# Start-up of a fused transformer kernel: pixel positions earlier, half of a weight split later, and the zero fill behind the first text rows

## The chip, the cores and the metric

The program runs on one core of one Trainium2 chip. The metric is the device time of one execution in microseconds (us). The engines are PE (TensorE), DVE (VectorE), ACT (ScalarE), POOL (GpSimd) and SP (SyncE, which here only issues transfers). Each runs its own list of instructions in order, and they meet through semaphores.

## The reference, cut to what matters

Thirty-two samples of 384 tokens of width 192 are built from image pixels and text, sent through two attention layers and two mixture-of-experts layers:

```python
gathered = x[:, :, curve[:, 1], curve[:, 0]]                    # 256 pixels of 3 channels a sample
img = jnp.einsum('bcn,ec->bne', gathered, proj_w) + proj_b
txt = segm_table[segment_label] + pos + token_table[tokens]      # 128 text rows a sample
h = jnp.concatenate([img, txt], axis=1)
h = h + attention_0(layernorm(h))        # 12 heads of 16, 32 latent tokens
h = h + moe_0(layernorm(h))              # 5 experts, each: silu(x @ gate) * (x @ up) @ down
h = h + attention_1(layernorm(h))        # 6 heads of 32, causal, low rank
h = h + moe_1(layernorm(h))              # 8 experts of fixed capacity, rows gathered by index
```

## The kernel before

`token_stages` does all but the last layer, `expert_stage` the last one. `token_stages` has two blocks. All engines meet at a barrier at the end of each.

The **set-up block** loads constants and weights and prepares tiles. SP issues 31 loads in the order of the list `loads` (L388), all counted by one semaphore, `loaded`. Entries 0 to 4 are the constants `cst`, the set-up constants (they lie in `rope_a`), the pixel curve `curve_i` and the token and segment numbers `ids_i`. Then SP waits until `split_weights(0)` is done and issues the three loads of the up weights into the same scratch, `raw`, which is the space of the tiles `probs` and `hid` (L391). DVE first clears tiles (L431 to L442), waits for all 31 loads, and then works down a list: identity matrices (L445 to L447), `split_weights(0)` (L423 to L428: each gate weight as a rounded part and the rest), a long cast and masks (L450 to L454), the pixel positions `pix_i` (L455 to L465), the transposed patches (L469), and `split_weights(1)` on the up weights. POOL waits for `pix_i` and gathers the pixels (L407). PE transposes them (L477), and DVE copies the result.

The **body** holds everything for the 32 samples. They are staged as a pipeline of four streams w, x, y, z (embedding, first attention, first experts, second attention) whose order is a string written out by hand (`ORDER`). Step r works on stream w of sample r, x of sample r-1, and so on, so the first steps, 0 to 2, hold only part of the work. At its start SP issues 29 transfers that fill the expert rows in DRAM, `xs_dram`, with zeros (L575). POOL starts step 0 with `own_proj` (L599) and two gathers of text rows, `tokrow` and `segrow` (L602, L605), and adds them once they have landed (L610, L613). DVE then takes statistics (L1038). In stream x, DVE's unit `values(2)` (L1089 to L1095) waits for `vrstd`, a power that POOL takes (L662). The fill has to be complete before POOL's first scatter of rows (L671, which waits on `zeroed`).

DVE's two waits for loads in the set-up block:

```python
dve.wait_ge(set_v, n)
dve.wait_ge(loaded, 16 * len(loads))
...
dve.wait_ge(ups_loaded, 48)
split_weights(1)
```

Of the kernel before, what the change touches and what calls it, by code (L numbers as in the profile page):

```python
# [5 lines left out]
F32 = mybir.dt.float32  # L6
# [4 lines left out]
ALU = mybir.AluOpType  # L11
# [3 lines left out]
P = 128  # L15
# [9 lines left out]
VOCAB, NSEG, IMG = 8000, 3, 128  # L25
# [15 lines left out]
D2 = D - P  # L41
# [172 lines left out]
def token_stages(nc, consts, img, txt, seg, curve, projw, projb, tok_table, seg_table, wqkv,  # L214
# [5 lines left out]
    with ctx:  # L220
# [6 lines left out]
        def sem(name):  # L227
            return ctx.enter_context(nc.semaphore(name))
# [110 lines left out]
        def c(name, inner=None):  # L339
# [12 lines left out]
        ffn_split = sem("ffn_split")  # L352
        zero_ready = sem("zero_ready")

        n_zero = NROWS // (P * 8)
        halves = lambda ap: ap.rearrange("(k p) n -> p k n", p=KH)
# [24 lines left out]
          + [(proj[i * B:(i + 1) * B, :], row(projw[i:i + 1, :], B)) for i in range(3)]  # L381

        with nc.Block() as block:
            @block.sync
            def _(sp):
                sp.wait_ge(set_p, 4)
                for dst, src in loads:
                    sp.dma_start(dst, src).then_inc(loaded, 16)  # L388
                sp.wait_ge(ffn_split, 4)
                for dst, rows, src in ffn_rows:  # L390
                    sp.dma_start(dst[rows, 0:n_gate].rearrange("p (e i) -> p e i", e=E0),  # L391
                                 up_w[:, src, :].rearrange("e p i -> p e i")).then_inc(ups_loaded, 16)
# [20 lines left out]
            def _(dve):  # L413
# [6 lines left out]

                def split_weights(n):
                    cols, width = ffn_cols[n], ffn_cols[n].stop - ffn_cols[n].start
                    dve.tensor_copy(w_ffn[:, 0, cols], raw[0][:, 0:width]).then_inc(ffn_split, 1)  # L423
                    dve.tensor_copy(w_ffn[:, 2, cols], raw[1][:, 0:width]).then_inc(ffn_split, 1)
                    dve.wait_ge(ffn_split, 4 * n + 2)
                    dve.tensor_tensor(w_ffn[:, 1, cols], raw[0][:, 0:width], w_ffn[:, 0, cols].bitcast(F32),
                                      ALU.subtract).then_inc(ffn_split, 1)
                    dve.tensor_tensor(w_ffn[D2:P, 2, cols], raw[1][D2:P, 0:width],  # L428
                                      w_ffn[D2:P, 2, cols].bitcast(F32), ALU.subtract).then_inc(ffn_split, 1)

                nc.vector.memset(zeros[:], 0.0).then_inc(zero_ready, 1)  # L431
                dve.wait_ge(zero_ready, 1)
                chain(dve.memset(onesb[:], 1.0))
                for i in range(2):
                    chain(dve.tensor_copy(parts[i][:].rearrange("p s (a n) -> p (s a) n", n=P),
                                          zeros[:, :, 0:P].to_broadcast([P, 12, P])))
                    for tile_of in neg_max[i]:
# [5 lines left out]
                dve.wait_ge(set_v, n)  # L443
                dve.wait_ge(loaded, 16 * len(loads))
                chain(dve.tensor_copy(ident[:], setup_cst[:, _COLS["ident"]]))  # L445
                chain(dve.tensor_copy(identb[:], setup_cst[:, _COLS["ident"]]))
                chain(dve.tensor_copy(identr[:], setup_cst[:, _COLS["ident"]]))  # L447
                split_weights(0)
                row = SHIFT_ROW[1]
# [4 lines left out]
                chain(dve.tensor_copy(before[:], setup_cst[:, _COLS["before"]]))  # L454
                chain(dve.tensor_copy(drop[:], c("drop", 2)))  # L455

                chain(dve.tensor_scalar(curve_f[:], curve_i[:], 0.0, float(IMG - 1), ALU.max, ALU.min))
                chain(dve.tensor_scalar(ids_f[:, 0, :], ids_i[:, 0, :], 0.0, float(VOCAB - 1), ALU.max, ALU.min))
                chain(dve.tensor_scalar(ids_f[:, 1, :], ids_i[:, 1, :], 0.0, float(NSEG - 1), ALU.max, ALU.min))
                dve.wait_ge(set_v, n)  # L460
                chain(dve.tensor_copy(ids_i[:], ids_f[:]))
                chain(dve.scalar_tensor_tensor(pix_f[:], curve_f[:, :, 1], float(IMG), curve_f[:, :, 0],
                                               ALU.mult, ALU.add))
                dve.wait_ge(set_v, n)
                dve.tensor_copy(pix_i[:], pix_f[:]).then_inc(pix_ready, 1)  # L465
                dve.wait_ge(patch_tr, 2)
                dve.wait_ge(set_p, 8)
                for t in range(2):
                    chain(dve.tensor_copy(patches_t[0:3 * B, t, :], bank_v[t][0:3 * B, 0:P]))  # L469
                dve.wait_ge(ups_loaded, 48)  # L470
                split_weights(1)

# [38 lines left out]
        def body(active, image_w, image_z, fill=()):  # L511
# [58 lines left out]
            with nc.Block(no_gpsimd_drain=True) as block:  # L570

                @block.sync
                def _(sp):
                    for n in fill:
                        sp.dma_start(xs_dram[n * 8 * P:(n + 1) * 8 * P, :].rearrange("(p r) d -> p r d", r=8),  # L575
                                     zeros[:].to_broadcast([P, 8, DX])).then_inc(zeroed, 16)
# [203 lines left out]
                def _(pe):  # L780
# [100 lines left out]
                    for r, what, *at in order:  # L881
# [95 lines left out]
                        elif what == "ffn":  # L977
                            e, m = at
                            for name, fill, full in (("gate", fill_a, a_full), ("up", fill_v, v_full)):
                                bank = fill(name, e, m)  # L980
# [36 lines left out]
                def _(dve):  # L1017
# [49 lines left out]
                    def values(n):  # L1067
# [13 lines left out]
                        elif n == 1:  # L1081
# [4 lines left out]
                                              ).then_inc(vvar_ready, 1)  # L1086
                        else:
                            dve.wait_ge(vrstd_ready, nth["x"][r] + 1)
                            step(dve.tensor_tensor(  # L1089
# [565 lines left out]
```

## Time and profile before

| | us |
|---|---|
| median of 3 runs | 4603.84 |
| the three runs | 4586.52, 4603.84, 4605.22 |
| the profiled execution, its own time | 4596.28 |
| its span, first to last instruction | 4594.5 |
| start of the body | 42.5 |
| last fill transfer issued | 160.7 |
| first scatter of expert rows issued | 339.2 |

The profile is of one execution. Its span is 1.8 us less than its own time. Shares are of the span: PE is busy 93% of it, DVE 62%, ACT 49%, POOL 51%. Start times in the rows count from the first instruction. In a row of the timeline the bracket says how long the engine had been idle before it and what ended the wait.

### The profile page before, as it was taken

Reading aid. Unit: us, or ns where it says so; the run is one execution under the profiler, and the core shown is the slowest. Engines: PE = TensorE matmul, PEld = TensorE weight load, DVE = VectorE, ACT = ScalarE, POOL = GpSimd, SP = SyncE. Lnnn points to the kernel's source line nnn. Section 1 sums busy time; section 2 is a strip of 40 time slices with the busy share of each in tenths; the row PEclk is TensorE's granted clock in tenths of the full one; section 3 lists DMA queues with packets and bytes.
Section 4 is the critical chain, followed back from the end, with each engine's and each line's share of the span. In section 5 each row is a group of like instructions: output and inputs, shape, how many; then the busy total and the mean of one; then the engine's idle time right before and its main releaser. Section 6 shows DMA issues by size and latency. Waiting matters only on the chain. (4 is left out here: it accounts for less than half of the span.)

```text
span 4594.5 us, 77772 instructions
## 1 busy us (share of the span) xinstructions
PE 4277.7 (93%) x26706; PEld 3303.2 (72%) x26706; DVE 2864.9 (62%) x8055; ACT 2257.5 (49%) x5154; POOL 2361.8 (51%) x2439
## 2 busy tenths in 40 slices
PE   2799999999999999999999999999999699999999
PEld 1566666766666666666666667666666489999999
DVE  4476777777777767676767677676775333333333
ACT  1455555555555555555555555555554233333333
POOL 2345555555555555555555555555553245555555
PEclk8799999999999999999999999999999799999999
DMA  8500000000000000000000000000000022222221
GB/s 161 93 8 10 16 9 12 9 12 10 11 11 11 11 11 13 8 13 10 15 11 13 9 12 9 12 9 12 11 9 9 16 70 48 64 74 64 72 63 21
DMA packets 158998, 122.08 MB, mean 27 GB/s; under 512 B 63807, under 2 KB 150358, under 8 KB 158614
## 3 DMA queue, kind: packets, MB, share of 16 engines
q1 hardware_dynamic: 123990, 80.19, 8.1%
q0 software_dynamic: 34624, 36.92, 3.1%
q8 instruction: 223, 3.65, 0.3%
q14 instruction: 161, 1.32, 0.1%
HBM read 76.75 MB, written 74.58 MB: 33 GB/s over the span
## 5 line engine op out<-in xcount | busy, mean ns | idle before, releaser
L760 ACT ACTIVATE probs<-bank_a 128x384 f32<-128x384 f32 (+2 forms) x1728 | 692.0, 453 | 671.0 <-PE bank_a L857 425.8
L1104 DVE TENSOR_REDUCE neg_max<-bank_v 128x1 f32<-128x352 f32 (+3 forms) x1728 | 777.2, 491 | 198.2 <-PE bank_v L832 107.0
L652 POOL TENSOR_SCALAR gate_tanh<-gate_tanh 128x384 f32<-128x384 f32 x320 | 382.2, 1195 | 679.9 <-ACT gate_tanh L777 677.1
L832 PE MATMUL bank_v<-heads_t 50*128 50x352 f32 (+4 forms) x1728 | 402.0, 401 | 77.3 <-DVE neg_max L1104 55.0
L875 PE MATMUL bank_o<-probs,v 128*32 128x384 f32 (+3 forms) x3456 | 441.6, 481 | 4.0 <-ACT sums_t L765 0.3
L832 PEld LDWEIGHTS bank_v<-heads_t 50*128 50x128 f32 (+1 forms) x1728 | 215.1, 194 | 301.3 <-DVE neg_max L1104 142.7
L857 PE MATMUL bank_a<-heads_t 50*128 50x384 f32 (+3 forms) x1728 | 388.2, 386 | 45.3 <-ACT probs L760 38.7
L619 POOL TENSOR_TENSOR rstd<-ve,pow_half 128x3 f32<-128x3 f32 x128 | 113.8, 889 | 578.0 <-DVE ve L1043 576.0
L1406 POOL DMA_INDIRECT out_tokens<-res,token x232 | 230.9, 995 | 331.8 <-DVE res L1592 281.8
L983 PE MATMUL bank_a<-ffn_x,w_ffn 128*128 128x384 f32 x1600 | 389.9, 377 | 0.0
L992 PE MATMUL bank_v<-w_down,hid 128*128 128x192 f32 x1920 | 365.2, 342 | 3.1 <-DVE h_y L1260 1.4
L983 PE MATMUL bank_v<-ffn_x,w_ffn 128*128 128x384 f32 x1600 | 355.7, 355 | 0.0
L654 POOL TENSOR_TENSOR hid<-gate_tanh,hid 128x384 f32<-128x384 f32 x320 | 331.4, 1036 | 33.0 <-DVE hid L1249 7.3
L749 ACT ACTIVATE heads_t<-bank_a 1x384 fp32r<-1x384 f32 x576 | 277.5, 482 | 136.3 <-PE bank_a L845 128.6
L992 PEld LDWEIGHTS bank_v<-w_down,hid 128*128 128x128 f32 x1920 | 318.9, 196 | 35.2 <-issue 31.2
L1585 DVE TENSOR_TENSOR e_hid<-e_bank_v,gated 128x384 f32<-128x384 f32 (+1 forms) x320 | 173.4, 544 | 263.2 <-PE e_bank_v L1471 261.2
L857 PEld LDWEIGHTS bank_a<-heads_t 50*128 50x128 f32 (+1 forms) x1728 | 211.8, 192 | 173.5 <-ACT probs L760 113.5
L1471 PE MATMUL e_bank_a<-split_t,w_in 128*128 128x384 f32 (+1 forms) x1600 | 332.5, 338 | 2.7 <-DVE split_t L1540 2.7
L1249 DVE TENSOR_TENSOR hid<-bank_v,half_gate 128x384 f32<-128x384 f32 x320 | 177.4, 554 | 240.5 <-PE bank_v L983 197.4
L1471 PE MATMUL e_bank_v<-split_t,w_in 128*128 128x384 f32 (+1 forms) x1600 | 325.3, 333 | 0.0
L1442 PE MATMUL e_bank_a<-w_out,e_hid 128*128 128x192 f32 x1856 | 314.8, 326 | 0.5 <-DVE e_hid L1585 0.5
L983 PEld LDWEIGHTS bank_a<-ffn_x,w_ffn 128*128 128x128 f32 x1600 | 286.0, 203 | 39.0 <-issue 24.2
(227 smaller groups left out, 8934.2 us busy)
## 6 DMA issues: line engine op xcount, KB each, us to landing
xs_dram<-zeros SPq DMA_DIRECT2D x29, 780.0 KB, 19.4
rows<-xs_dram SPq DMA_DIRECT2D x232, 96.0 KB
out_tokens<-h_z SPq DMA_DIRECT2D x32, 288.0 KB, 2.3
rows<-xs_dram SPq DMA_DIRECT2D x232, 33.5 KB
raw<-in_w SPq DMA_DIRECT2D x8, 512.0 KB, 3.9
raw<-in_w SPq DMA_DIRECT2D x16, 256.0 KB, 5.2
sofar<-out_tokens,token POOLq DMA_INDIRECT x232
out_tokens<-res,token POOLq DMA_INDIRECT x232
```

What stands on the lines that cost most here:

```text
L652: step(pool.tensor_scalar(gate_tanh[:, m, :], gate_tanh[:, m, :], 1.0, None, ALU.add))
L654: pool.tensor_tensor(hid[:, e % 2, m, :], gate_tanh[:, m, :], hid[:, e % 2, m, :], ALU.mult).then_inc(hid_ready, 1)
L749: ins = act.activation(heads_t[k][to:to + 1, b, :], bank[at:at + 1, 0:T], ACT.Copy)
L760: act.activation(probs[:, n % NPROBS, i, lo:T], empty("score", k, g, kt, i)[:, lo:T], ACT.Exp, scale=DHS[k] ** -0.5).then_inc(a_free, 1)
L832: mm = pe.matmul(bank[:, 0:keys], heads_t[k][r:r + rows, b, tile[t]], heads_t[k][r:r + rows, 6 + b, 0:keys], start=True, stop=(k == 0))
L857: mm = pe.matmul(bank[:, lo:T], heads_t[k][at:at + rows, 6 + b, tile[kt]], heads_t[k][at:at + rows, b, lo:T], start=True, stop=(k == 0))
L875: mm = pe.matmul(bank_o[k][i * rows:(i + 1) * rows, lo:T], v[:, kt, PER_GROUP[k] * g + i, :], probs[:, probs_of[r, k, g, kt] % NPROBS, i, ...
L983: mm = pe.matmul(bank[:, 0:T], w_ffn[:, wb, first:first + P], ffn_x[:, xb, :], start=(n == 0), stop=(n == len(products) - 1))
L992: mm = pe.matmul(bank[:, 0:D], hid[:, e % 2, m, tile[t]], w_down[:, m, e, :], start=(m == 0), stop=(m == 1))
L1104: dve.tensor_reduce(neg_max[k][g % 2][:, t, at:at + 1], bank[:, 0:keys], AX.X, ALU.max, negate=True).then_inc(v_free, 1)
L1442: mm = pe.matmul(bank[:, 0:D], hid[:, ch % 2, m, t * P:(t + 1) * P], w_out[ch // NCHUNK % 2][:, m, :], start=(m == 0), stop=(m == NM - 1))
L1471: mm = pe.matmul(bank[:, 0:width], w[:, wb, at:at + P], x[:, xb, 0:width], start=(n == 0), stop=(n == 4))
```

## The change

It has four parts. Entries 0 to 4 of `loads` get a semaphore of their own, `first_loaded`, and DVE waits for them first and then works out the pixel positions (with `drop` and `ident`) before it clears its tiles. The wait for the other 26 loads stands behind the clearing. `split_weights(1)` leaves the set-up block: DVE does it in the body, in `values(2)` of the first step that has stream x, ahead of the wait for `vrstd`; PE waits for it once, before its first unit `ffn`. SP waits for both text gathers of step 0 before it issues the zero fill. The order of everything else is the same.

```diff
+        FIRST_LOADS = 5
...
+        def split_weights(dve, n):
+            cols, width = ffn_cols[n], ffn_cols[n].stop - ffn_cols[n].start
+            dve.tensor_copy(w_ffn[:, 0, cols], raw[0][:, 0:width]).then_inc(ffn_split, 1)
+            dve.tensor_copy(w_ffn[:, 2, cols], raw[1][:, 0:width]).then_inc(ffn_split, 1)
+            dve.wait_ge(ffn_split, 4 * n + 2)
+            dve.tensor_tensor(w_ffn[:, 1, cols], raw[0][:, 0:width], w_ffn[:, 0, cols].bitcast(F32),
+                              ALU.subtract).then_inc(ffn_split, 1)
+            dve.tensor_tensor(w_ffn[D2:P, 2, cols], raw[1][D2:P, 0:width],
+                              w_ffn[D2:P, 2, cols].bitcast(F32), ALU.subtract).then_inc(ffn_split, 1)
...
-                for dst, src in loads:
-                    sp.dma_start(dst, src).then_inc(loaded, 16)
+                for n, (dst, src) in enumerate(loads):
+                    sp.dma_start(dst, src).then_inc(first_loaded if n < FIRST_LOADS else loaded, 16)
...
+                dve.wait_ge(first_loaded, 16 * FIRST_LOADS)
+                chain(dve.tensor_copy(drop[:], c("drop", 2)))
+                chain(dve.tensor_copy(ident[:], setup_cst[:, _COLS["ident"]]))
...
+                dve.tensor_copy(pix_i[:], pix_f[:]).then_inc(pix_ready, 1)
                 nc.vector.memset(zeros[:], 0.0).then_inc(zero_ready, 1)
...
-                dve.wait_ge(loaded, 16 * len(loads))
-                chain(dve.tensor_copy(ident[:], setup_cst[:, _COLS["ident"]]))
+                dve.wait_ge(loaded, 16 * (len(loads) - FIRST_LOADS))
...
-                dve.wait_ge(ups_loaded, 48)
-                split_weights(1)
...
                 def _(sp):
+                    sp.wait_ge(rows_in, 32)
                     for n in fill:
...
                         elif what == "ffn":
                             e, m = at
+                            if at == [0, 0] and not nth["y"][r]:
+                                pe.wait_ge(ffn_split, 8)
...
                         else:
+                            if not nth["x"][r]:
+                                dve.wait_ge(ups_loaded, 48)
+                                split_weights(dve, 1)
                             dve.wait_ge(vrstd_ready, nth["x"][r] + 1)
```

DVE in the second half of the set-up block, before; `w_ffn` is the split weights, `pix_i` the pixel positions:

```order
L450 CAST heads_t<-onesb 1x2304
...
L455 COPY drop<-cst 128x6
L457 TENSOR_SCALAR curve_f<-curve_i 128x4
...
L465 CAST pix_i<-pix_f 128x2 [waits set_v]
L469 COPY patches_t<-bank_v 96x128 [waits set_p,patch_tr]
L469 COPY patches_t<-bank_v 96x128
L423 CAST w_ffn<-probs 128x1280 [waits ups_loaded]
L424 CAST w_ffn<-hid 128x1280
L426 TENSOR_TENSOR w_ffn<-probs,w_ffn 128x1280 [waits ffn_split]
L428 TENSOR_TENSOR w_ffn<-hid,w_ffn 64x1280
L383 UNCONDITIONAL_BRANCH
```

DVE at the start and at the end of the set-up block now:

```order
L434 COPY drop<-cst 128x6 [waits first_loaded]
L435 COPY ident<-rope_a 128x128
L436 TENSOR_SCALAR curve_f<-curve_i 128x4
...
L444 CAST pix_i<-pix_f 128x2 [waits set_v]
L445 MEMSET zeros 128x195
...
L459 CAST identb<-rope_a 128x128 [waits loaded,set_v]
...
L463 CAST heads_t<-onesb 1x2304
...
L471 COPY patches_t<-bank_v 96x128 [waits set_p,patch_tr]
L471 COPY patches_t<-bank_v 96x128
L395 UNCONDITIONAL_BRANCH
```

The positions moved from behind the long wait to the head of the list, in front of the clearing; the block now ends with the copies of the patches.

DVE in the body, at the first `values` units (`sums_t` holds centred values, `v` is their tile), before:

```order
L1085 TENSOR_SCALAR vvar<-vms 128x36 [waits dve_step]
L1215 CAST heads_t<-bank_v 128x4x128 [waits v_full]
L1089 TENSOR_TENSOR v<-sums_t,vrstd 128x36x16 [waits vrstd_ready]
L1092 TENSOR_TENSOR v<-v,lng 128x36x16 [waits dve_step]
L1095 TENSOR_TENSOR v<-v,lnb 128x36x16 [waits dve_step]
```

and now:

```order
L1088 TENSOR_SCALAR vvar<-vms 128x36 [waits dve_step]
L1221 CAST heads_t<-bank_v 128x4x128 [waits v_full]
L387 CAST w_ffn<-probs 128x1280 [waits ups_loaded]
L388 CAST w_ffn<-hid 128x1280
L390 TENSOR_TENSOR w_ffn<-probs,w_ffn 128x1280 [waits ffn_split]
L392 TENSOR_TENSOR w_ffn<-hid,w_ffn 64x1280
L1095 TENSOR_TENSOR v<-sums_t,vrstd 128x36x16 [waits vrstd_ready]
L1098 TENSOR_TENSOR v<-v,lng 128x36x16 [waits dve_step]
L1101 TENSOR_TENSOR v<-v,lnb 128x36x16 [waits dve_step]
```

The four instructions of the second split stand between the last cast of the attention blocks and the wait for `vrstd`.

## Rows read from the trace of the kernel before

**Rows 1.** The page: busy us, share of the span, instructions.

```profile
PE 4277.7 (93%) x26706; PEld 3303.2 (72%) x26706; DVE 2864.9 (62%) x8055; ACT 2257.5 (49%) x5154; POOL 2361.8 (51%) x2439
```

**Rows 2.** Timeline, 23 to 43 us: start, length, engine, line, instruction, idle before.

```profile
23.01 0.23 DVE L445 COPY ident<-rope_a 128x128 f32<-128x128 f32 x1 [13.58 <-DMA proj<-in_projw]
...
29.88 0.17 DVE L455 COPY drop<-cst 128x6 f32<-128x6 f32 x1
...
30.61 0.17 DVE L465 CAST pix_i<-pix_f 128x2 int32<-128x2 f32 x1
...
32.50 0.98 POOL L407 DMA_INDIRECT rope_b<-in_img,pix_i  x1 [0.30 <-issue]
...
37.24 0.48 DVE L469 COPY patches_t<-bank_v 96x128 f32<-96x128 f32 x2 [6.47 <-PE bank_v L477]
37.65 0.81 DVE L423 CAST w_ffn<-probs 128x1280 fp32r<-128x1280 f32 x1
...
40.76 1.49 DVE L428 TENSOR_TENSOR w_ffn<-hid,w_ffn 64x1280 fp32r<-64x1280 f32 x1
42.52 1.28 ACT L721 ACT_TABLE_LOAD   x1 [42.52 <-PEq L383]
```

**Rows 3.** Timeline, 0 to 10 us: DVE's two equal casts and a POOL memset.

```profile
1.23 3.29 DVE L435 CAST parts<-zeros 128x1536 fp32r<-128x1536 f32 x1
3.65 0.93 POOL L404 MEMSET pow_half<- 128x36 f32 x1
5.26 0.89 DVE L435 CAST parts<-zeros 128x1536 fp32r<-128x1536 f32 x1
```

**Rows 4.** Timeline of SP's queue; then the first 5 us by engine, clock, DMA.

```profile
3.37 0.43 SPq L388 DMA_DIRECT2D ids_i<-in_seg  x1
...
28.50 1.29 SPq L391 DMA_DIRECT2D hid<-in_up_w  x2
```

```profile
0.00:5.00 5.00, 0.00 (x0) 0.00 (x0) 4.01 (x5) 0.00 (x0) 4.05 (x13) 1.00 0.42 116
```

**Rows 5.** Timeline, POOL's text gather of step 0; landing times of the pixel gathers.

```profile
44.88 0.95 POOL L605 DMA_INDIRECT segrow<-in_seg_table,idx  x1 [0.31 <-issue]
56.14 0.59 POOL L610 TENSOR_TENSOR segrow<-segrow,cst 128x192 f32<-128x192 f32 x1 [10.30 <-DMA segrow<-in_seg_table,idx]
```

```profile
DMA to landing us min/median/max: 4.0/4.4/4.8
```

**Rows 6.** Landing times of the 32 `tokrow` gathers.

```profile
DMA to landing us min/median/max: 3.3/3.5/11.2
```

**Rows 7.** Timeline, 78 to 100 us: step 1 on POOL and DVE.

```profile
78.92 6.14 POOL L662 TENSOR_TENSOR vrstd<-vvar,pow_half 128x36 f32<-128x36 f32 x1 [1.08 <-DVE vvar L1085]
...
85.09 1.05 DVE L1089 TENSOR_TENSOR v<-sums_t,vrstd 128x576 f32<-128x576 f32 x1 [5.66 <-POOL vrstd L662]
...
98.26 0.58 POOL L610 TENSOR_TENSOR segrow<-segrow,cst 128x192 f32<-128x192 f32 x1 [9.13 <-DMA segrow<-in_seg_table,idx]
...
99.61 0.88 DVE L1038 BATCH_NORM_STATS2 st<-h_w 128x6 f32<-128x192 f32 x3 [3.31 <-POOL h_w L613]
```

**Rows 8.** Timeline, a later `vrstd` and DVE inside it.

```profile
273.26 6.13 POOL L662 TENSOR_TENSOR vrstd<-vvar,pow_half 128x36 f32<-128x36 f32 x1 [2.43 <-DVE vvar L1085]
...
277.22 0.21 DVE L1239 TENSOR_TENSOR ohw<-oh,wk 128x48 f32<-128x48 f32 x1
```

**Rows 9.** Stretches: PE, PEld, DVE, ACT, POOL busy (count), clock, DMA share, GB/s.

```profile
72.00:148.00 76.00, 46.90 (x209) 22.88 (x210) 29.10 (x66) 28.30 (x61) 18.98 (x20) 0.50 1.14 177
...
42.50:175.00 132.50, 78.84 (x336) 47.48 (x336) 50.60 (x134) 40.52 (x86) 40.17 (x51) 0.65 1.12 179
```

**Rows 10.** Stretches, L875 alone: PE busy, PEld busy, clock, DMA share, GB/s.

```profile
85.00:150.00 65.00, 13.34 (x72) 1.95 (x72) 0.50 1.14 178
200.00:265.00 65.00, 7.47 (x72) 1.52 (x72) 1.00 0.00 1
```

**Rows 11.** Timeline: POOL's first scatter of expert rows.

```profile
339.22 1.12 POOL L671 DMA_INDIRECT xs_dram<-xn_z,slot_i  x1 [0.87 <-DVE slot_i L1176]
```

More of the change, by code:

```diff
@@ L353, in token_stages @@
         zero_ready = sem("zero_ready")
+        first_loaded = sem("first_loaded")
+        FIRST_LOADS = 5
         n_zero = NROWS // (P * 8)
@@ L419, in chain @@
                     ins.then_inc(set_v, 1)
[L421 to L429, printed above, removed]
+                dve.wait_ge(first_loaded, 16 * FIRST_LOADS)
+                chain(dve.tensor_copy(drop[:], c("drop", 2)))
+                chain(dve.tensor_copy(ident[:], setup_cst[:, _COLS["ident"]]))
+                chain(dve.tensor_scalar(curve_f[:], curve_i[:], 0.0, float(IMG - 1), ALU.max, ALU.min))
+                chain(dve.tensor_scalar(ids_f[:, 0, :], ids_i[:, 0, :], 0.0, float(VOCAB - 1), ALU.max, ALU.min))
+                chain(dve.tensor_scalar(ids_f[:, 1, :], ids_i[:, 1, :], 0.0, float(NSEG - 1), ALU.max, ALU.min))
+                dve.wait_ge(set_v, n)
+                chain(dve.tensor_copy(ids_i[:], ids_f[:]))
+                chain(dve.scalar_tensor_tensor(pix_f[:], curve_f[:, :, 1], float(IMG), curve_f[:, :, 0],
+                                               ALU.mult, ALU.add))
+                dve.wait_ge(set_v, n)
+                dve.tensor_copy(pix_i[:], pix_f[:]).then_inc(pix_ready, 1)
                 nc.vector.memset(zeros[:], 0.0).then_inc(zero_ready, 1)
@@ L443, in _ @@
                 dve.wait_ge(set_v, n)
-                dve.wait_ge(loaded, 16 * len(loads))
-                chain(dve.tensor_copy(ident[:], setup_cst[:, _COLS["ident"]]))
+                dve.wait_ge(loaded, 16 * (len(loads) - FIRST_LOADS))
                 chain(dve.tensor_copy(identb[:], setup_cst[:, _COLS["ident"]]))
                 chain(dve.tensor_copy(identr[:], setup_cst[:, _COLS["ident"]]))
-                split_weights(0)
+                split_weights(dve, 0)
                 row = SHIFT_ROW[1]
@@ L454, in _ @@
                 chain(dve.tensor_copy(before[:], setup_cst[:, _COLS["before"]]))
[L455 to L465, printed above, removed]
                 dve.wait_ge(patch_tr, 2)
```

## The prediction

> **What bounds the kernel now.** I read the page first. PE is busy 93% of the span [rows 1], but the change touches only the first 100 us, where PE has nearly nothing to do, so that share says nothing of its worth. What counts there is a chain of waits that every later step hangs on, because after it the streams run on with no anchor in time. So I read the timeline of the set-up and of steps 0 and 1, asking at each barrier which engine comes last.
>
> In the set-up DVE comes last. It has 13.58 us of idle time until all loads are in at 23.0, works until `pix_i` at 30.8, idles 6.47 us while POOL gathers pixels and PE transposes them, copies the patches, splits the up weights, and ends at 42.25 (40.76 + 1.49). Everyone starts the body at 42.52 [rows 2]. In step 0 POOL issues its second text gather at 44.88 and gets it only at 56.14, 11.26 us after the issue, since the fill's transfers were put on the same DMA engines at 42.5 [rows 5]. The same kind of gather lands in 3.5 us at the median over the kernel [rows 6]. In step 1 DVE idles 5.66 us for POOL's `vrstd`, and then 3.31 us for text rows that again came late under the fill [rows 7].
>
> **The change part by part.**
>
> *Pixel positions early.* The first five loads are issued by 3.8 us, and by 5.0 us the DMA engines had moved 116 GB/s x 5 us = 580 KB [rows 4]. The five hold 581 KB by their shapes (284 + 262 + 2 + 16 + 16). They are the head of one queue, so I take them as landed at 6 to 7 us. The nine small instructions then need about 1.1 us: from `drop` at 29.88 to the end of `pix_i` at 30.78 is 0.90 [rows 2], and `ident` adds about 0.2. The pixel gathers go out near 8 and should be in by 15, transposed soon after. The clearing now follows the positions. It ended at 9.43 before (23.01 - 13.58) and began at 0.83, so 8.6 us; 2.4 of these were one cast that took 3.29 us beside POOL's memsets where its twin took 0.89 [rows 3]. Say 6.2 to 8.6 us behind 8, done by 17 at the latest. The remaining loads arrive at 22.9 as before, so all of it is hidden with 6 us to spare, and costs nothing. If that cover were gone, each us past 22.9 would cost a us.
>
> Behind 23.0 DVE's list loses four things: the positions (0.90), `ident` (0.14 of pitch), the idle time for the transposes (6.47), and the second split (42.25 - 37.65 = 4.60) [rows 2]. The sum is **12.1 us**, and DVE ends at 30.1. The next latest is SP: its last up load was issued by 29.8 (28.50 + 1.29) [rows 4], now 0.14 earlier. It doesn't bind, but nothing more can be gained there. The body starts at about 30.4.
>
> *Fill behind the first text rows.* Step 0's gathers now share the DMA engines only with the tail of the up loads. So did the pixel gathers before: issued at 32.50 three to four us behind the up loads, landed 4.0 to 4.8 us after issue [rows 2, 5]. The text gather goes out 2.36 us into the body, at 32.8, the same place relative to the up loads. Each of the two carries 98 KB by its shape in place of 49, at the 179 GB/s of this stretch [rows 9] about 0.3 us more. I take 4.7 in place of 11.26: **6.6 us**. The bounds are 3.3 us (the shortest `tokrow` gather), a gain of 8.0, and 4.8 + 0.6, a gain of 5.9. Add, statistics and the rest of step 0 follow at the same distances.
>
> The fill itself starts near 37.5 in place of 42.5 and takes 132.5 us [rows 9], so it ends near 170. The first scatter that needs it is issued at 339.2 [rows 11], now about 320. There are 150 us of slack, so the added wait of SP costs nothing. Step 1's text rows still travel under the fill and their wait of 3.31 us stays.
>
> *The second split in the body.* The up loads have landed some 25 us before it. DVE reaches it when the cast ahead of `v` ends, at 79.43 on the old scale, and stood idle to 85.09 [rows 7]. The split needs 4.60 us and ends at 84.03, inside POOL's 6.14 us of `vrstd`. Hence nothing, with 1.0 us to spare. Queued behind it are `v`, then the maxima that PE waits for. PE's single wait before its first `ffn` comes some 90 us later and is long satisfied.
>
> Whether POOL and DVE can run side by side here is the open point. Rows show both answers. Early on, the cast of 3.29 us ended 2.4 us late, about when POOL's row of memsets ended, and POOL's last memset, on 36 columns, took 0.93 us, ending with that cast [rows 3]: neither ran while the other did. But inside a later `vrstd` DVE's `ohw`, with both inputs in SBUF, took 0.21 us, its usual time, and so in 14 of 15 such cases [rows 8]. So this power doesn't keep DVE's two-input reads out. No row shows a DVE cast of SBUF data inside `vrstd`. Two bounds then: nothing, or the split is shut out until `vrstd` ends at 85.06. In that case DVE runs 4.6 us later, of which step 1's text wait (3.31) can absorb part, if POOL's own gather isn't delayed too: 1.3 to 4.6 us. I take nothing, since the nearest row for this very instruction is [rows 8], but keep both ends.
>
> The Trainium skill (SBUF — State Buffer, "Who interferes with whom") says that VectorE in a two-port copy mode and GpSimd take a shared port pair exclusively, for the whole instruction, whoever issues first. The memset rows agree with it, and the `ohw` row doesn't for reads. By it the two casts of the split would wait for the whole 6.14 us.
>
> **Sum.** 12.1 + 6.6 = 18.7 us. Against the profiled execution's own time that is 4596.3 - 18.7 = 4577.6; against the median 4603.8 - 18.7 = 4585.1. The profiled time is 7.6 us under the median of the runs, and the middle of the four times known (4586.5, 4596.3, 4603.8, 4605.2) is 4600.1. I go by that: 4600.1 - 18.7 = 4581.4, say **4582 us**.
>
> **The rivals.**
>
> *Split hidden* (my forecast, 0.50): gain 18.0 to 20.1, from the bounds above.
>
> *Split shut out by `vrstd`* (0.37): gain 18.7 less 1.3 to 4.6, so 14.1 to 17.4, 4583 to 4586 from 4600.1. For it speak the memset rows, against it `ohw`.
>
> *The first loads come late* (0.04): if `first_loaded` passed only with everything at 22.9, positions and clearing would stand in a row behind it, 1.1 + 6.2 us that the idle time hid, and the change would not do what it says. Set-up then ends near 37.6, a gain of about 5 + 6.6 = 11.6, 4588 us. Against it speaks the byte count at 5.0 us.
>
> *TensorE's clock comes out better* (0.06): the granted clock is 0.50, the 1.2 GHz level, from 72 to 148 [rows 9], where PE waits between short bursts. L875 took 13.34 us there and 7.47 at the 2.4 GHz level [rows 10]. If the shift let the clock rise there, all PE work of the stretch (46.9 us busy) at 7.47/13.34 would give back up to 20 us, of which I count half as on the chain: gain 29, 4571 us. Against it: the bursts keep their shape.
>
> *Slower* (0.03): the clock stays at 1.2 GHz when the dense work begins near 175. By [rows 10] work of 1 us takes 1.79 there. To undo 18.7 us and lose another 23, 53 us of busy time would have to run at the low level that now runs at the high one. The dense stretches are the same instructions, so I see no reason for it; it would end near 4625 us. The Trainium skill (TensorE: Matmul & The Clock Gate, "The HAM clock gate") says the level follows recent PE activity in a window that runs free of the program, which makes a shift of a few us at each change of level likely, in either direction, and no more.
>
> **How the numbers follow.** About 0.5% (23 us) is what a measurement of this kernel can tell from no change. My gain is 0.41%, just under. Taking 18.7 off the four times known and drawing medians of three gives 4577.6 or 4585.1 equally often, against 4603.8 that is 0.57% or 0.41%. So a true gain under the bound would read as faster in half of the cases: 0.50 x 0.5 from the hidden split, 0.37 x 0.3 from the shut-out one (4603.8 x 0.995 = 4580.8 is then reached only by its best), and 0.05 from the clock, together 0.41. Slower is the last rival and a bit of scatter, 0.04; the rest is same, 0.55. The range goes from the clock's case with a fast draw (4571 less 8) to the shut-out split with the largest loss on the slowest time (4605.2 - 14.1 = 4591) and the late loads on it (4593.6), with 7 us for a slow draw: 4563 to 4600.
>
> **What the changed profile would show.** `pix_i` ends near 8 us and the patch copies are DVE's last rows of the set-up, near 30, with no idle time before them. The body begins at 30.4 (29.5 to 31.5). POOL's `segrow` add starts near 37.5, with some 3.5 us of idle time before it; the first zero transfer is issued then. The split's first cast begins some 18.7 us before 79.4, near 60.7, and takes 0.8; if it takes 6 or starts only as `vrstd` ends, the shut-out rival holds. `v` then starts near 66.4 (hidden) or 70 to 71 (shut out). The first scatter comes near 320.5. I am wrong if the body starts after 33, if `segrow` lands later than 6 us after its issue, or if the first scatter has moved by less than 14 or more than 24 us.

## The result and the profile after

| | before | after |
|---|---|---|
| median (us), seven runs each | 4591.68 | 4572.65 |
| lowest to highest | 4586.52 to 4605.22 | 4569.41 to 4581.45 |
| span of the profiled execution | 4594.5 | 4570.9 |

The medians differ by 19.0 us, or 0.41%. The ratio as it was worked out over all the runs is 0.9957 (0.43%), with a 95% interval of 0.9945 to 0.9970, which is a gain of 14 to 25 us. So the changed kernel is faster: the interval is clear of 1, though the gain is inside the 0.5% that was to count as no change.

The page of the changed kernel, engine by engine (busy us, share of the span, instructions), answers to [rows 1]:

```profile
PE 4269.6 (93%) x26706; PEld 3292.7 (72%) x26706; DVE 2866.7 (63%) x8055; ACT 2259.7 (49%) x5154; POOL 2365.8 (52%) x2439
```

The counts are the same and the shares move by a point at most. A page can't show a change of this kind, the timeline does. Its rows for the changed kernel (start, length, engine, line, instruction, idle time before and what ended it), set-up first, then steps 0 and 1:

```profile
3.65 0.12 POOL L416 MEMSET pow_half<- 128x36 f32 x1
...
5.96 0.17 DVE L434 COPY drop<-cst 128x6 f32<-128x6 f32 x1 [5.96 <-DMA ids_i<-in_seg]
...
6.83 0.17 DVE L444 CAST pix_i<-pix_f 128x2 int32<-128x2 f32 x1
...
13.29 0.24 PEld L477 LDWEIGHTS bank_v<-ident,rope_b 128*96 128x96 f32 x2 [13.29 <-DMA rope_b<-in_img,pix_i]
...
23.08 0.23 DVE L459 CAST identb<-rope_a 128x128 bf16<-128x128 f32 x1 [9.76 <-DMA proj<-in_projw]
...
28.44 1.29 SPq L403 DMA_DIRECT2D hid<-in_up_w  x2
...
29.82 0.48 DVE L471 COPY patches_t<-bank_v 96x128 f32<-96x128 f32 x2
30.57 1.28 ACT L722 ACT_TABLE_LOAD   x1 [30.57 <-PEq L395]
...
32.93 0.95 POOL L606 DMA_INDIRECT segrow<-in_seg_table,idx  x1 [0.31 <-issue]
...
36.52 0.59 POOL L611 TENSOR_TENSOR segrow<-segrow,cst 128x192 f32<-128x192 f32 x1 [2.64 <-DMA segrow<-in_seg_table,idx]
...
58.48 6.14 POOL L663 TENSOR_TENSOR vrstd<-vvar,pow_half 128x36 f32<-128x36 f32 x1 [1.08 <-DVE vvar L1088]
58.92 0.82 DVE L387 CAST w_ffn<-probs 128x1280 fp32r<-128x1280 f32 x1
...
62.03 1.49 DVE L392 TENSOR_TENSOR w_ffn<-hid,w_ffn 64x1280 fp32r<-64x1280 f32 x1
...
64.66 1.05 DVE L1095 TENSOR_TENSOR v<-sums_t,vrstd 128x576 f32<-128x576 f32 x1 [1.14 <-POOL vrstd L663]
...
67.76 0.94 POOL L606 DMA_INDIRECT segrow<-in_seg_table,idx  x1 [0.31 <-issue]
...
79.27 0.58 POOL L611 TENSOR_TENSOR segrow<-segrow,cst 128x192 f32<-128x192 f32 x1 [10.56 <-DMA segrow<-in_seg_table,idx]
...
80.62 0.88 DVE L1041 BATCH_NORM_STATS2 st<-h_w 128x6 f32<-128x192 f32 x3 [4.73 <-POOL h_w L614]
...
318.79 1.12 POOL L672 DMA_INDIRECT xs_dram<-xn_z,slot_i  x1 [0.88 <-DVE slot_i L1182]
```

Read against [rows 2], [rows 5], [rows 7] and [rows 11], the same work starts earlier by the following:

| anchor | before | after | earlier by |
|---|---|---|---|
| body starts (ACT's table load) | 42.52 | 30.57 | 11.95 |
| step 0's `segrow` is added | 56.14 | 36.52 | 19.62 |
| `v` in step 1 | 85.09 | 64.66 | 20.43 |
| step 1's statistics | 99.61 | 80.62 | 18.99 |
| first scatter issued | 339.22 | 318.79 | 20.43 |
| end of the span | 4594.5 | 4570.9 | 23.6 |

The set-up gave 11.95 us and the text rows 7.67 more. From there to the first scatter the shift moves between 19.0 and 20.4. The last 3.2 us of the span's gain came behind the first scatter in this pair of executions, and the medians, with 19.0 us, don't show them.

### The profile page after: what moved, and what is told of

It reads as the page before. It is cut to its first block and busy times, and to the rows that moved or that the text cites. A ratio compares the mean times of both kernels' runs of the same rounds, so it can differ in the third digit from the quotient of the medians.

```text
span 4570.9 us, 77773 instructions
## 1 busy us (share of the span) xinstructions
PE 4269.6 (93%) x26706; PEld 3292.7 (72%) x26706; DVE 2866.7 (63%) x8055; ACT 2259.7 (49%) x5154; POOL 2365.8 (52%) x2439
```

## The experiments

Each is an edit of the changed kernel unless it says otherwise. The time at which all loads are in was 23.0 us in the executions before and after, and 25.0 to 26.0 in the later ones, whatever the edit. So the set-up is compared from that point: anchors are given in us after the first DVE instruction behind the load wait (23.01 before, 23.08 after). The last column is the time of the profiled execution itself. One such time can't tell a few us out of 4590 (seven times of the kernel before spread over 18.7 us), so the runs are judged by their anchors; only h and j were timed several times.

| run | body | `segrow` added | `v` | statistics, step 1 | first scatter | time |
|---|---|---|---|---|---|---|
| before | 19.51 | 33.13 | 62.08 | 76.60 | 316.21 | 4596.28 |
| after | 7.49 | 13.44 | 41.58 | 57.54 | 295.71 | 4572.65 |
| a_positions_only | 17.59 | 31.78 | 60.98 | 76.46 | 318.89 | 4601.54 |
| b_split_only | 14.60 | 29.16 | 58.02 | 72.26 | 310.74 | 4586.62 |
| c_fill_only | 19.28 | 25.22 | 53.47 | 69.80 | 307.71 | 4579.56 |
| d_no_fill_wait | 7.50 | 19.46 | 48.70 | 64.30 | 305.20 | 4589.37 |
| e_split_back | 17.45 | 23.40 | 52.33 | 67.83 | 310.02 | 4595.84 |
| f_all_loads_first | 14.87 | 20.82 | 48.98 | 64.70 | 302.97 | 4589.10 |
| g_split_twice | 7.49 | 13.43 | 46.15 | 60.39 | 300.07 | 4590.39 |
| i_casts_early | 7.30 | 13.37 | 42.51 | 58.30 | 296.77 | 4583.95 |
| h_fill_after_two | 7.49 | 13.46 | 41.61 | 52.75 | 293.96 | 4571.54 |
| j_both | 7.30 | 13.24 | 42.49 | 53.63 | 293.68 | 4570.72 |
| k_changed_again | 7.49 | 13.53 | 42.64 | 58.56 | 296.91 | 4572.98 |
| l_late_start | 10.36 | 16.33 | 44.59 | 60.55 | 298.82 | 4585.15 |

**Positions alone.** The other two parts are undone.

```diff
@@ set-up block, DVE, end
+                dve.wait_ge(ups_loaded, 48)
+                split_weights(dve, 1)
@@ body, SP
-                    sp.wait_ge(rows_in, 32)
@@ body, DVE and PE
-                            if not nth["x"][r]:
-                                dve.wait_ge(ups_loaded, 48)
-                                split_weights(dve, 1)
-                            if at == [0, 0] and not nth["y"][r]:
-                                pe.wait_ge(ffn_split, 8)
```

> The kernel before with only the positions worked out early (own semaphore for the first five loads); the second split still ends the set-up, the fill starts at once. My theory: the two set-up edits are not a sum of their own gains. The second split has to wait for the up loads, which can be issued only after the first split (28.0 us) and land near 35.5 us, so the split starts there and not at 30.3: body start 40.3 to 41.0 (42.5 before, 30.6 in the changed kernel), a gain of only about 2 us, first scatter of expert rows at 337 to 338 (339.2 before). Rival, gains by durations: the idle time of 6.47 us and 1.1 us of small work are gained, body start at 35.0, first scatter near 331.7.

The body came 17.59 after the loads, 1.92 earlier than before. The timeline of this run, the split's first cast:

```profile
37.79 0.83 DVE L387 CAST w_ffn<-probs 128x1280 fp32r<-128x1280 f32 x1 [5.49 <-DMA hid<-in_up_w]
```

The 6.47 us that DVE had stood idle for the patches is now 5.49 us of idle time for the up loads, which before had landed under it. The first scatter came at 343.98 us and not at 337 to 338. Of that the loads explain 2.1 us. The rest is behind the set-up: both text gathers took longer than before (11.84 and 11.03 us after their issue, before 11.26 and 10.07), which left 0.14 of the 1.92 us at step 1's statistics, and from there to the first scatter it took 242.43 us where the kernel before had 239.61, with the clock low for longer (below, with the run after two steps).

**Split alone.** Positions and fill as before.

```diff
@@ set-up block, DVE
-                dve.wait_ge(first_loaded, 16 * FIRST_LOADS)
...
-                dve.wait_ge(loaded, 16 * (len(loads) - FIRST_LOADS))
+                dve.wait_ge(loaded, 16 * len(loads))
@@ behind the masks, before the patches
+                dve.tensor_copy(pix_i[:], pix_f[:]).then_inc(pix_ready, 1)
@@ body, SP
-                    sp.wait_ge(rows_in, 32)
```

> The kernel before with only the second split moved into the body. My theory: the set-up still waits for the pixels and ends with the patch copies at 37.7 us, body start at 37.9, a gain of 4.6; the split hides inside POOL's vrstd, so the first scatter is at 334.6 (339.2 less 4.6). Together with the run of the positions alone this gives 4.6 + 2 = 6.6 us, while both together gave 11.9: the rest belongs to neither alone. Rival: the split in the body costs its 4.6 us after all, first scatter at 339.

The body came 4.91 us earlier. In the timeline of this run the split stands inside the power:

```profile
76.92 6.14 POOL L661 TENSOR_TENSOR vrstd<-vvar,pow_half 128x36 f32<-128x36 f32 x1 [1.08 <-DVE vvar L1086]
77.35 0.82 DVE L387 CAST w_ffn<-probs 128x1280 fp32r<-128x1280 f32 x1
78.08 0.82 DVE L388 CAST w_ffn<-hid 128x1280 fp32r<-128x1280 f32 x1
...
83.09 1.05 DVE L1093 TENSOR_TENSOR v<-sums_t,vrstd 128x576 f32<-128x576 f32 x1 [1.14 <-POOL vrstd L661]
```

Both casts keep their usual length while the power runs, and the power keeps its 6.14 us. The first scatter came 5.5 us earlier, so the split in the body cost nothing there. At the start of the body positions alone gave 1.92 and the split alone 4.91, 6.83 in sum. Together they gave 12.02. The other 5.2 us belong to neither: two waits of DVE, for the patches and for the up loads, covered each other, and only with both taken off the path does the time go.

**Fill alone.** Against the kernel before, one line.

```diff
                 def _(sp):
+                    sp.wait_ge(rows_in, 32)
```

> The kernel before with only the wait of SP for both text gathers of step 0 before the zero fill. My theory: body start stays at 42.5, segrow lands 3.6 us after its issue at 44.9, so POOL adds at 48.5 in place of 56.1, a gain of 7.6 us; in step 1 the text rows are still late and may take back up to 1.4 us; first scatter at 331.5 to 333. Rival: the fill's own start, later by 6 us, is felt somewhere, first scatter later than 335.

The timeline of this run, the gather of step 0:

```profile
46.69 0.95 POOL L606 DMA_INDIRECT segrow<-in_seg_table,idx  x1 [0.31 <-issue]
50.27 0.59 POOL L611 TENSOR_TENSOR segrow<-segrow,cst 128x192 f32<-128x192 f32 x1 [2.63 <-DMA segrow<-in_seg_table,idx]
```

It landed 3.58 us after its issue. `segrow` was added 7.9 us earlier, `v` came 8.6 and the first scatter 8.5 us earlier.

**No wait before the fill.** The reverse of the last: the changed kernel without that line.

```diff
-                    sp.wait_ge(rows_in, 32)
```

> The changed kernel without the wait of SP before the fill (both set-up edits kept). My theory: body start 30.6 as in the changed kernel, text rows of step 0 under the fill again, segrow added at about 44 (landing 11 us after issue) in place of 36.5, all later anchors 7.6 us later: v at 72.3, first scatter near 326.4. Rival, the up loads still in flight make it worse than before (fill, ups and gather share the engines): segrow later than 46.

The body came at 7.50 as after. The gather of step 0, in the timeline of this run:

```profile
34.86 0.95 POOL L605 DMA_INDIRECT segrow<-in_seg_table,idx  x1 [0.31 <-issue]
44.47 0.59 POOL L610 TENSOR_TENSOR segrow<-segrow,cst 128x192 f32<-128x192 f32 x1 [8.66 <-DMA segrow<-in_seg_table,idx]
```

It was added 9.61 us after its issue instead of 3.59: `segrow` was 6.0 us later, `v` 7.1 and the first scatter 9.5. I had expected 7.6. Of the 9.5 us, 2.7 lie between step 1's statistics and the first scatter (240.90 us in place of 238.17), where the clock was low for longer, and are not shown to be the fill's. How long a gather takes behind the fill isn't fixed: step 1's took from 9.78 us (split alone) to 11.88 us (fill alone) in the twelve profiles with the fill under it, step 0's from 9.61 us here to 12.20 (split alone), and no edit orders these values.

**Split back in the set-up**, everything else changed.

```diff
@@ set-up block, DVE, end
+                dve.wait_ge(ups_loaded, 48)
+                split_weights(dve, 1)
@@ body, DVE
-                                split_weights(dve, 1)
```

> The changed kernel with the second split put back at the end of the set-up (positions early and fill wait kept). Anchors counted from the first instruction of DVE after the wait for the loads, since that wait ends at 23.0 or 25.1 from one execution to the next: body start 19.5 before, 7.5 in the changed kernel, v 62.1 and 41.6. My theory: as with the positions alone, the split waits for the up loads; body start 17.6, then the text rows land 3.6 after issue, v at 53.5 less 1.9 = 51.7. Rival: moving the split is worth its own 4.6 us only, body start at 12.1, v at 46.2.

The timeline of this run:

```profile
37.89 0.83 DVE L387 CAST w_ffn<-probs 128x1280 fp32r<-128x1280 f32 x1 [5.36 <-DMA hid<-in_up_w]
```

The body came at 17.45, so moving the split is worth 9.96 us once the positions are early: 4.6 of work and 5.4 of wait. The fill's wait has no part in it, since the run of the positions alone, which lacks that wait, has its body at 17.59.

**One wait for all loads**, with the order of the changed kernel.

```diff
                 dve.wait_ge(first_loaded, 16 * FIRST_LOADS)
+                dve.wait_ge(loaded, 16 * (len(loads) - FIRST_LOADS))
```

> The changed kernel, but the positions wait for all 31 loads, so that positions and clearing of tiles both stand behind that wait. It measures what the semaphore of its own buys, the rival of late first loads in the prediction. My theory: 1.0 us of positions and 6.2 us of clearing are bare, body start 7.5 + 7.2 = 14.7 after the loads' end, v at 48.8; a pixel gather of 3.6 to 4.4 us is hidden behind the clearing. Rival: POOL's memsets no longer collide and the clearing hides in POOL's or SP's own work, body start under 12.

The body came at 14.87. The separate semaphore is worth 7.4 us, and this is what "the first loads come late" would have looked like. In the changed kernel `drop` starts at 5.96, so that rival is refuted.

**The split twice.** The same instructions a second time, which the spare time in `vrstd` can't hold. (The counts that DVE and PE wait for rise with them.)

```diff
                                 split_weights(dve, 1)
+                                dve.wait_ge(ffn_split, 8)
+                                split_weights(dve, 1, 1)
```

> The changed kernel with the second split done twice in a row in the body (the same values again), so 9.2 us stand where POOL's vrstd covers 5.7. My theory: v is late by 4.6 less the 1.1 us that were to spare, 3.5 us (v at 45.1 after the loads' end), but step 1's text rows come late anyway (DVE waits 3.3 to 4.7 us for them), so from step 1's statistics on nothing or at most 1 us is left: statistics at 57.5 and first scatter at 295.7 to 297 after the loads' end. Rival: POOL's own_proj and gather are held up by DVE's casts and two-input instructions, the text rows come 2 to 4 us later too and the whole 3.5 us stays, first scatter at 299 or later.

The timeline of this run around the end of the power:

```profile
61.86 6.70 POOL L663 TENSOR_TENSOR vrstd<-vvar,pow_half 128x36 f32<-128x36 f32 x1 [1.08 <-DVE vvar L1088]
...
67.67 0.82 DVE L388 CAST w_ffn<-hid 128x1280 fp32r<-128x1280 f32 x1
67.97 0.88 POOL L600 TENSOR_TENSOR own_proj<-proj,cst 97x192 f32<-97x192 f32 x1
68.53 1.68 DVE L390 TENSOR_TENSOR w_ffn<-probs,w_ffn 128x1280 fp32r<-128x1280 f32 x1
68.81 1.44 POOL L602 COPY idx<-ids_i 128x2 int32<-128x2 int32 x1
...
84.64 0.58 POOL L611 TENSOR_TENSOR segrow<-segrow,cst 128x192 f32<-128x192 f32 x1 [10.52 <-DMA segrow<-in_seg_table,idx]
```

`v` came 4.57 us later, step 1's statistics 2.85 and the first scatter 4.36. Of each, 0.86 us lie ahead of the edit: the power itself started at 36.26 us after the loads in place of 35.40, a difference that the repeated run below shows too. Counted from the start of the power, `v` is 3.7 us late, the statistics 2.0 and the first scatter 3.5.

So DVE's wait for the text rows took up 1.7 of the 3.7 us, and the rest is on POOL. Beside DVE's work its `own_proj` took 0.88 us (0.51 at this place in the changed kernel) and the copy of `idx` 1.44 (0.72 there), and it issued the gather of step 1 11.12 us after the start of the power in place of 9.28, 1.84 late. The further 1.5 us at the first scatter lie in the stretch from the statistics on (239.68 us in place of 238.17), where the clock was low for longer, and are not shown to be the edit's. My theory, 297 at most at the first scatter, failed; the rival that named POOL's gather had the mechanism. Work on DVE that overruns the power also holds up the POOL work whose wait should have hidden it.

**Casts that need the late loads moved behind the masks.**

```diff
-                dve.wait_ge(loaded, 16 * (len(loads) - FIRST_LOADS))
-                chain(dve.tensor_copy(identb[:], ...
-                split_weights(dve, 0)
@@ behind the masks, before the patches
+                dve.wait_ge(loaded, 16 * (len(loads) - FIRST_LOADS))
+                chain(dve.tensor_copy(identb[:], ...
+                split_weights(dve, 0)
```

> The changed kernel with the cast of 1.36 us into heads_t and the three mask casts (1.8 us in all) moved ahead of the wait for the 26 loads, where DVE idles 9.8 us. My theory: SP is next: its last up load is issued 6.65 us after the loads' end and nothing of that moves, so the body starts 6.9 to 7.0 in place of 7.5, a gain of 0.5 and not 1.8. Rival: DVE alone sets the end, body start at 5.7.

The body came at 7.30, only 0.19 us earlier, where I had expected 6.9 to 7.0. (`v` came 0.93 later, by the clock of the stretch before it, as in the repeated run below.) The timeline of this run: SP's last up load, DVE's last row, and the start of the body.

```profile
30.07 0.49 DVE L471 COPY patches_t<-bank_v 96x128 f32<-96x128 f32 x2
30.50 1.30 SPq L403 DMA_DIRECT2D hid<-in_up_w  x2
32.44 1.28 ACT L722 ACT_TABLE_LOAD   x1 [32.44 <-PEq L395]
```

DVE is done at 30.55 (30.07 + 0.48), 1.8 us earlier against the loads than in the changed kernel, and SP at 31.80 (30.50 + 1.30). SP is now the last of the two at the barrier, and the body starts 0.64 us behind it.

**The fill behind the text rows of two steps.**

```diff
-                    sp.wait_ge(rows_in, 32)
+                    sp.wait_ge(rows_in, 64)
```

> The changed kernel with the fill behind the text rows of steps 0 and 1 (the wait counts 64 in place of 32). My theory: step 1's rows land 3.5 us after issue in place of 11.4, DVE's wait of 4.7 us for them goes, and the rest of step 1 comes 4.7 us earlier; the fill runs from 72 to 204 us, far from the first scatter near 314. First scatter 291 after the loads' end (295.7 in the changed kernel); time ratio to the kernel before 0.9947 (the changed kernel 0.9957). Rival: POOL's or ACT's own work is due at the same time and takes the wait's place, so less than 2 us are gained, ratio 0.9957.

The timeline of this run:

```profile
70.27 0.95 POOL L606 DMA_INDIRECT segrow<-in_seg_table,idx  x1 [0.31 <-issue]
73.95 0.58 POOL L611 TENSOR_TENSOR segrow<-segrow,cst 128x192 f32<-128x192 f32 x1 [2.73 <-DMA segrow<-in_seg_table,idx]
...
78.31 0.87 DVE L1041 BATCH_NORM_STATS2 st<-h_w 128x6 f32<-128x192 f32 x3
```

The text wait of step 1 is gone and its statistics came 4.8 us earlier. At the first scatter only 1.75 us of it was left. Over six times the ratio to the kernel before was 0.9958 (0.9945 to 0.9972), no better than the change itself, where I had expected 0.9947. Where it went shows in the stretches from step 1's statistics to the first scatter (start:end, length, then PE, PEld, DVE, ACT, POOL busy with counts, granted clock, DMA share, GB/s), first of the changed kernel, then of this one:

```profile
80.62:318.79 238.17, 201.92 (x1185) 136.58 (x1185) 145.10 (x391) 118.20 (x268) 98.42 (x101) 0.85 0.42 68
```

```profile
78.31:319.52 241.21, 206.53 (x1190) 139.66 (x1190) 145.30 (x392) 120.02 (x272) 98.35 (x100) 0.83 0.68 97
```

The same instructions but for a few at the edges take 3.0 us longer at a mean clock of 0.83 in place of 0.85. With two levels of 1 and 0.5, the time at 1.2 GHz is (1 - clock)/0.5 of the stretch: 71.5 and 82.0 us, each to within 2.4 by the rounding. So 3.0 of the 4.8 us went back in a stretch where TensorE was longer at the low level. Over all runs this stretch takes 237.9 to 238.5 us where the low level holds 71.5 us (after, b, c, f, i, k, l), 239.6 to 240.1 at 77 (before, g, j) and 240.9 to 242.4 at 82 (a, d, e, h). The fill also ran longer into this stretch (last transfer issued at 203.0 in place of 152.1, 97 GB/s in place of 68). That it costs anything there is not shown.

**Both of the last two.**

```diff
-                    sp.wait_ge(rows_in, 32)
+                    sp.wait_ge(rows_in, 64)
@@ and the casts behind the masks, as above
```

> Both: fill behind two steps' text rows and the small casts ahead of the wait for the loads. My theory: 4.7 + 0.5 = 5.2 us over the changed kernel, ratio to the kernel before 0.9946. Rival: the two overlap or are lost again, ratio 0.9957 or above.

The ratio to the kernel before was 0.9963 (0.9953 to 0.9974). First scatter 293.68 after the loads, 2.0 us earlier than in the profile after, and none of it shows in the time, where I had expected a ratio of 0.9946. The median of eleven times was 4576.33 us.

**The changed kernel once more**, unchanged.

> The changed kernel unaltered, once more. Over the profiles so far the stretch from segrow's add to v took either 28.1 to 28.3 us (TensorE 10.2 to 10.7 us of it at the 1.2 GHz level) or 28.9 to 29.3 us (11.5 to 13.9 us at that level), and the stretch from step 1's statistics to the first scatter 237.9 to 238.5 us (71.5 us at that level), 239.6 to 240.1 (77) or 240.9 to 242.4 (82). Theory, the clock: where the level changes differs from one execution to the next, so this run may show other values than 28.1 and 238.2 with the same program, and the stretch's length goes with its time at the low level by 0.3 to 0.4 us a us. Rival, the program: the lengths belong to the kernel, and this run gives 28.1 and 238.2 again wherever its loads end.

Its set-up agrees to 0.01 us (7.49) and `segrow` to 0.09. From there to `v` it took 29.11 us where the first profile had 28.14. The two stretches, first of the changed kernel's first execution, then of this one:

```profile
36.52:64.66 28.14, 12.92 (x56) 8.73 (x56) 15.34 (x34) 7.39 (x14) 16.40 (x18) 0.81 1.11 185
```

```profile
39.19:68.30 29.11, 14.08 (x56) 9.53 (x56) 15.27 (x34) 7.26 (x14) 16.22 (x18) 0.77 1.10 165
```

With 56 matmuls in each, TensorE is at the low level for 10.7 and 13.4 us of them, its busy time is 1.16 longer, and the stretch 0.97. The kernel is the same, so a difference of a microsecond in this stretch can't be put down to an edit. In the next stretch the two executions agree (238.17 and 238.35 us).

**Two clearings more at the end of the set-up.** Does a body that starts later by 2.87 us simply shift?

```diff
                     chain(dve.tensor_copy(patches_t[0:3 * B, t, :], bank_v[t][0:3 * B, 0:P]))
+                dve.wait_ge(set_v, n)
+                for _ in range(2):
+                    chain(dve.memset(v1[:], 1.0))
+                    dve.wait_ge(set_v, n)
```

> The changed kernel with 2.4 to 2.6 us of idle work at the end of the set-up (the tile v1 cleared twice more), everything behind it later by as much. Body start 9.9 to 10.1 after the loads' end. Theory, the clock: the shift is passed on in full up to segrow's add, and from there on to within 1 us (v) and 4 us (first scatter, 296 to 302 after the loads' end), the rest being the time at the 1.2 GHz level. Rival: the shift is passed on exactly, v at 44.1 and first scatter at 298.2.

`segrow` came 2.89 us later, `v` 3.01, the statistics 3.01 and the first scatter 3.11. Against the repeated run of the same kernel they come to 1.95 (`v`) and 1.91 (first scatter). So a shift of the start is passed on to the first scatter to within a microsecond, which is as far apart as two executions of one kernel are. Whether it is passed on exactly these runs can't tell.

## Why the prediction was right, point by point

**The whole.** 18.7 us were predicted and 19.0 measured. The time of 4572.65 us lies in the range but 9.4 below the 4582 named. The gain isn't the cause, the base is: "4600.1" as the middle of four known times was 8.4 above the 4591.7 that seven runs gave. With that base the same sum gives 4573.0. For the same reason the step "drawing medians of three" gave "faster" 0.41; with seven runs each, the gain read as what it was, just inside the bound. That 18.7 and 19.0 agree to 0.3 us is in part luck: the interval of the ratio allows 14 to 25 us, and the first scatter had moved by 20.4 where 18.7 were forecast. The errors are in the terms, below. None of the three signs of being wrong came: the body started at 30.57, `segrow` was there 3.59 us after its issue, and the first scatter moved by 20.4.

**Set-up, "12.1 us".** Measured 12.02 after the loads and 11.95 in absolute time. `drop` started at 5.96 (I had said 6 to 7), `pix_i` ended at 7.00, the transposes began at 13.29 and the clearing was done at 13.32 (23.08 - 9.76), earlier than the 17 allowed. The cover was 9.8 us where I had said 6. Runs a, b and e take the terms apart: the idle time for the patches pays only if the split goes as well. The sum was right because it took both off. As a list of four independent terms it would have misled about each part: 7.5 us for positions alone (0.90 + 0.14 + 6.47), where 1.92 were measured.

**"The next latest is SP".** Shown by the run with the casts moved: DVE was done 1.25 us before SP, and of its 1.8 us the body gained 0.19.

**Text rows, "6.6 us".** This is the term that was mis-sized: 7.67 were measured, and 7.9 with the fill's wait alone. The gather was in 3.59 us after its issue, not 4.7. I had taken the pixel gathers' 4.0 to 4.8 [rows 5] as the price of travelling behind the up loads and added 0.3 for a second gather. The step that failed is "the same place relative to the up loads". Before, SP had issued its last up load by 29.79, and the pixel gathers went out 1.3 and 2.7 us behind that and landed in 4.8 and 4.0 us. In the changed kernel that point is 29.73. The `segrow` gather goes out 3.2 us behind it and the `tokrow` gather 1.9 us. The timeline's row of the second, and its landing time:

```profile
31.60 1.02 POOL L603 DMA_INDIRECT tokrow<-in_tok_table,idx  x1 [0.28 <-POOL idx L602]
```

```profile
DMA to landing us min/median/max: 4.3/4.3/4.3
```

It landed in 4.3 us, and in 3.4 in the run that starts late, where it goes out 4.7 us behind the last up load; `segrow`'s landed in 3.5 in both. So the surcharge does go with the place behind the up loads, and 3 us behind them little of it is left. It is not the pixel gathers' own: with everything else landed (one wait for all loads) they took 2.9 and 3.5 us. The 0.3 us for the second gather don't show either. `tokrow`'s median of 3.5 [rows 6] would have given 7.8. The measured number fell between the bounds of 5.9 and 8.0.

**Split hidden.** Right, with v's idle time 1.14 where 1.0 was expected. Both casts took 0.82 us inside the power. The reason given, that this power doesn't keep DVE out, holds beyond what the `ohw` row could show. The rival of a split shut out by `vrstd` did not occur: the first cast ran from 58.92, inside the power. With the split doubled `v` was 3.7 us late and the text wait took up 1.7 of it; POOL's gather was held by 1.8, the condition that the prediction had named.

**"Step 1's wait of 3.31 us stays".** It grew to 4.73: the gather took 11.51 us after its issue in place of 10.07 (88.19 to 98.26 before). This gave 1.4 of the 20.4 us back at that anchor. The stretch from there to the first scatter was 1.4 shorter (238.17 against 239.61), at a low level of 71.5 us against 77. That the second makes up for the first by a mechanism is not shown.

**TensorE's clock.** The rival of a large gain did not occur. The mean clock from 72 to 148 us is 0.59 after and 0.50 before [rows 9], but these are other parts of the program, which has moved by 19 us. The "shift of a few us at each change of level" fits what was seen in stretches where the level differed: 1 us in one execution against another of the same kernel, 1.4 in this change, 3.0 against the fill after two steps. The rival "slower" did not occur either: the whole interval of the ratio is under 1.

**What stays open.** Why the low level lasts 71.5 us in some kernels and 82 in others between step 1's statistics and the first scatter. It could be set by where the bursts of the first steps fall, or by the moment of the execution. It matters here, because the differences of 1.4 to 4 us in this stretch are as large as some of the parts that were to be measured. Two executions of the changed kernel agree (71.5 each), which speaks for the program. Against a rule by the start alone speaks that five other kernels, whose body starts from 7.3 to 19.3 us after the loads, share that value. More profiles of the kernel with the fill after two steps would tell the two apart, and were not taken.

## What to carry to other kernels

Where an engine waits twice in a row for different things, the waits may cover each other: cost the parts of a change together, and ask of each part alone what is late next. A bulk fill that nothing needs for over 250 us should be issued behind the small gathers that the first steps wait for, and one line brought the first scatter forward by 8.5 us here. At gains under half a per cent, take the base from as many runs as there are, since three runs and a profile put it 8 to 12 us too high, more than any error in the sum.

## What the chip showed that I had not expected

- A POOL power of 6.14 us and DVE casts between SBUF tiles run side by side: 0.82 us each inside it, their length outside it too. The Trainium skill (SBUF — State Buffer, "Who interferes with whom") says that the shared port pair is locked for the whole instruction. The early rows agree with it: `pow_half`'s memset took 0.12 us in the changed kernel, where no cast ran beside it, and 0.93 before, and the twin casts took 0.90 and 1.02 in place of 3.29 and 0.89 [rows 3]. The power doesn't. Only its end gave way, 6.70 us with a second pair of casts over it, and even then the next POOL instruction began 6.11 us after the start of the power, as in the changed kernel. The measurement decides.
- Short POOL work does lose time beside DVE: `own_proj` took 0.88 us instead of 0.51 while DVE ran the split, and a copy of 2 columns 1.44, where it took 0.72 beside `v` and 0.18 in step 2.
- A text gather of POOL is in 3.6 to 3.7 us after its issue when it goes out 3 us or more behind the up loads, and 9.6 to 12.2 us after it when the fill is under way (160 to 202 GB/s while these gathers were out).
- The time until the first loads' queue of 31 is empty varied from 23.0 to 26.0 us between executions, a spread that is more than the positions alone gave.
